# Moving half of the score matmuls behind the dense atoms of their slot in a fused attention and FFN block

## The edit

In slots 7, 15, 23 and 31 the scores are issued behind the slot's dense atoms instead of ahead of them. In slots 3, 11, 19 and 27, where the values follow the scores, nothing moves. Every list of the other engines, and every semaphore count, is as before.

```diff
                     if i % 8 == 1:
                         tail(s, i // 8)
-                    if i % 4 == 3:
+                    if i % 8 == 3:
                         next_scores(s, (i + 5) // 4)
-                    if i % 8 == 3:
                         values(s, i // 8)
                     for name, atom in PE_SLOTS[i]:
                         dense(s, name, atom)
+                    if i % 8 == 7:
+
+                        next_scores(s, (i + 5) // 4)
```

## What the kernel has to compute

```python
def block(x):                       # per batch: sa, ca, ga, sb, cb, gb from silu(c) @ wmod
    h = layernorm(x) * (1 + ca) + sa
    q, k, v = heads(h @ w_qkv.T)
    # causal, the last 256 keys, and the first 16 keys for everybody
    s = where(mask, q @ k.T / sqrt(32), -1e9)
    x = x + ga * (softmax(s) @ v @ w_out.T)
    h = layernorm(x) * (1 + cb) + sb
    s = h @ Win + bin                                  # 64 features
    g = sum(relu(s[..., None] * W1 + b1) * W2) + b2    # 16 hidden units for each
    return x + gb * (g @ Wout + bout)
```

## Baseline

| | before |
|---|---|
| median of 3 runs | 3613.21 us |
| profiled execution's own time | 3616.04 us |
| its span | 3614.3 us |
| granted TensorE clock, mean | 0.993 |
| TensorE busy (matmuls) | 3568.6 us, 99% |
| VectorE busy | 2383.0 us, 66% |
| ScalarE busy | 2362.4 us, 65% |
| GpSimd busy | 1581.4 us, 44% |
| TensorE's share of the chain that ended last | 94% |
| idle before L1003's weight loads (DN0, DN1), ended by VectorE's L839 | 23.0 us, 65 times |
| idle before VectorE's L796, ended by the scores | 650.9 us, 374 times |

### One profiled run, no edit

How to read it: one execution, slowest core, us unless ns; L and a number is a source line. 1 busy time by engine, 2 the same in 40 slices (tenths; PEclk the granted TensorE clock), 3 DMA queues, 4 the chain that set the end, 5 groups by cost and what they waited for, 6 DMA issues and landing times.

```text
span 3614.3 us, 114899 instructions
## 1 busy us (share of the span) xinstructions
PE 3568.6 (99%) x44191; PEld 2313.2 (64%) x44191; DVE 2383.0 (66%) x7844; ACT 2362.4 (65%) x6846; POOL 1581.4 (44%) x4168
## 2 busy tenths in 40 slices
PE   8999999999999999999999999999999999999997
PEld 6666666666666666666666666666666666666664
DVE  4676666666666666666766766766766766666664
ACT  2667667666666666666666666666666676676664
POOL 3444444444444444444434444444444444444443
PEclk9999999999999999999999999999999999999998
DMA  4212122122222122122122122222122121221121
GB/s 170 66 58 74 58 70 74 58 64 72 66 65 72 56 66 80 56 66 70 50 82 70 51 73 65 65 73 65 58 79 66 57 74 58 70 74 59 64 72 33
DMA packets 222067, 245.59 MB, mean 68 GB/s; under 512 B 50945, under 2 KB 149249, under 8 KB 221522
## 3 DMA queue, kind: packets, MB, share of 16 engines
q1 hardware_dynamic: 221522, 238.22, 21.0%
HBM read 168.20 MB, written 35.82 MB: 56 GB/s over the span
## 4 chain that ended last, share of the span: by engine, by line
PE 94%; DVE 2%; issue 2%; POOL 1%; ACT 1%; SPq 0%; DMA 0%; POOLq 0%; DVEq 0%; ACTq 0%
PE d_bank L985 25%; PE pt_bank L1074 13%; PE d_bank L993 12%; PE d_bank L989 11%; PE s_bank L1017 10%; PE pv_bank L1099 10%; PE d_bank L996 3%; PE pv_bank L1102 3%; PE d_bank L1003 3%; PE d_bank L978 2%; PE d_bank L1000 1%; PE pt_bank L1081 1%; PE s_bank L953 1%; DVE s_bank L796 0%; DVE tmp L839 0%
## 5 line engine op out<-in xcount | busy, mean ns | idle before, releaser
L667 ACT ACTIVATE pts<-pt_bank 128x512 f32<-128x512 f32 (+1 forms) x1024 | 596.0, 582 | 1043.6 <-PE pt_bank L1074 1036.4
L985 PE MATMUL d_bank<-ht,wqkv 128*128 128x256 f32 x4160 | 1096.5, 385 | 1.3 <-ACT ht L577 1.3
L530 POOL TENSOR_SCALAR_AFFINE_SELECT pts<-pts 128x256 f32<-128x256 f32 x896 | 390.1, 435 | 1575.6 <-ACT pts L667 1575.6
L599 ACT ACTIVATE probs<-probs,negm 128x272 f32<-128x272 f32 (+1 forms) x2052 | 1038.4, 508 | 45.4 <-DVE negm L814 45.4
L985 PEld LDWEIGHTS d_bank<-ht,wqkv 128*128 128x128 f32 x4160 | 721.2, 191 | 240.3 <-issue 182.0
L796 DVE COPY_PREDICATED s_bank<-beyond,s_bank 128x512 f32<-128x512 int8 x448 | 310.9, 694 | 577.8 <-PE s_bank L1017 575.9
L814 DVE CUSTOM_DVE_ANT_0 probs<-s_bank,mask_none 128x272 f32<-128x272 f32 x1664 | 633.8, 437 | 14.3
L1074 PE MATMUL pt_bank<-ident,probs 128*128 128x128 f32 x3968 | 618.5, 277 | 10.0 <-ACT tails L625 10.0
L1074 PEld LDWEIGHTS pt_bank<-ident,probs 128*128 128x128 f32 x3968 | 468.3, 141 | 244.5 <-issue 181.8
L532 POOL TENSOR_SCALAR_AFFINE_SELECT pts<-pts 128x256 f32<-128x256 f32 x1024 | 453.5, 443 | 231.0 <-ACT pts L667 231.0
L993 PE MATMUL d_bank<-wo,ot 128*128 128x512 f32 x1040 | 518.1, 601 | 1.2 <-DVE tmp L839 1.2
(11 more groups left out here) (105 smaller groups left out, 3679.1 us busy)
## 6 DMA issues: line engine op xcount, KB each, us to landing
xin<-in_x SPq DMA_DIRECT2D x66, 512.0 KB, 5.1
x<-in_x SPq DMA_DIRECT2D x66, 512.0 KB, 4.0
out<-x SPq DMA_DIRECT2D x66, 512.0 KB, 2.9
xt<-in_x_t SPq DMA_DIRECT2D x64, 512.0 KB, 3.6
kw<-kw SPq DMA_DIRECT2D x64, 512.0 KB, 4.1
rts<-scr_r SPq DMA_DIRECT2D x1024, 32.0 KB, 1.9
scr_r<-rinvt SPq DMA_DIRECT2D x1024, 1.0 KB
spread<-scr_s SPq DMA_DIRECT2D x64, 256.0 KB, 3.2
```

Source lines behind the costliest of these rows:

```text
L530: pool.affine_select(out=pair[:, :, FAR, :], in_=pair[:, :, DIAG, :], compare_op=ALU.is_ge, fill=0.0, base=-1, pattern=[[0, 2], [-1, P]], ...
L599: act.activation(probs[:, h, lo:KEPT], probs[:, h, lo:KEPT], ACT.Exp, scale=-1.0, bias=negm[:, tile, h:h + 1], accum_out=sums[:, tile, h:h ...
L667: act.activation(pts[:, h:h + 2, lo:3, :], pt_bank[:, :].rearrange("p (a b n) -> p a b n", a=2, b=2)[:, :, lo - 1:2, :], ACT.Copy).then_in ...
L985: return pe.matmul(bk[:, gi * CH:(gi + 1) * CH], wqkv[:, k, col:col + P], ht[:, par, k, :], start=k == 0, stop=k == KD - 1)
```

## Expected

The prediction took TensorE, busy for 99% of the span, to bound the kernel: 3613 us plus 55 us of waiting before DN0 less 10 us gained at three seams gives 3658 us, with a range of 3642 to 3670 us.

## Timing with the edit

Change in run time: +1.8%.

The kernel with the change takes 3676.84 us (median; 3676.42 to 3680.07), the one before 3613.2 us beside it: ratio 1.0176, 95% interval 1.0163 to 1.0189. That is 63.6 us slower, outside the predicted range on the slow side. The granted clock is 0.994 after and 0.993 before, so it has no part in it. Executions of one kernel fall into two groups about 3 us apart (of the kernel before, 3612.53 to 3614.7 us at a mean clock of 0.994 and 3615.76 to 3616.47 us at 0.993; the one profiled before is of the slower group), so small differences are known to about 3 us only.

The account below looks back on a forecast made before the run.

Parts of the forecast that it names:

- TensorE bounds the kernel and cannot make up a wait: Whole kernel: TensorE is busy for 99% of the span, so savings and waits on it both show in the time.
- The wait before DN0: Slot 15's later scores delay VectorE's reading of OP1's bank; TensorE stands still about 0.86 us in each of 64 steps, 55 us.
- The other three seams: Slots 7, 23 and 31: each moved seam gains about 0.05 us, 192 times, 10 us in all.
- The part that was borrowed from the values: Transpositions behind 32-wide work take 0.66 us instead of 0.60; scores were assumed to cost them the same 0.06 us.
- In slots 7, 23 and 31 VectorE and ScalarE have room for that.: In these slots VectorE and ScalarE can absorb scores that are ready later by the slot's dense atoms; no added wait.
- The sum: Whole kernel: 3613 us plus 55 us for slot 15 less 10 us at the other seams, 3658 us.
- The way to the other side: DN0 not held by the bank reading: four seams gain 256 times 0.05 us, about 3600 us; faster by over 0.2%: chance 0.07.

## Looking back

### Why the prediction was right in direction and fell short in size

(A launch is 64 steps of 32 slots each. OP1 is an output projection, DN0 the FFN's down projection that takes the same PSUM bank after it; a tail is the packed prefix probabilities of eight heads, transposed by TensorE and copied out by ScalarE; a seam is the place where other work follows the scores on TensorE.)

The main cause of the measured 63.6 us is that the scores of slot 15 come 0.86 us later, and that TensorE's next use of OP1's PSUM bank, DN0, hangs on them by VectorE's program order: copy, four row maxima, and only then the reading of the bank. With slot 15 alone changed the kernel took 54.7 us more; with the whole change and the reading moved ahead of the row maxima, 59.8 us of the 63.6 went away.

- **TensorE bounds the kernel and cannot make up a wait.** Right. Where one of the two waits was taken away alone, it came off the time in full: 0.944 us in each of 64 steps is 60 us, and 59.8 us went; 0.285 us is 18.2 us, and 18.4 us went.
- **The wait before DN0, 0.86 us a step and 55 us in all.** Right in mechanism and size. The stretch from slot 14's transpositions to slot 18's is 0.843 us a step longer, and slot 15 alone cost 54.7 us. The wait itself is larger, 0.944 us (4.988 less the 4.044 us that the interval takes when the bank is read first); the difference is the seam's gain, which ends in the wait, as was said.
- **The other three seams, in slots 7, 23 and 31, gain 10 us.** Right. With the wait in slots 8 to 12 left out of the sum, they gain 0.055, 0.040 and 0.047 us a step, 9 us. The part that was borrowed from the values, that transpositions behind 32-wide work take 0.66 us and not 0.60, holds behind scores too: they take 0.66 us after the change. The stretch with a slot's dense atoms became 0.104 us shorter when they went ahead of the scores. The Trainium skill, TensorEngine Tiling (Array Packing), section Key Properties, says that a change of the tiling mode drains TensorE; the trace agrees that there is a cost at the seam, and shows that it depends on what follows, 0.10 us before a projection and 0.05 to 0.06 before transpositions.
- **"In slots 7, 23 and 31 VectorE and ScalarE have room for that."** This step failed, for slot 7. Slots 23 and 31 did have room: with only these two changed the kernel took 4.0 us less. Slot 7 had not. The tail's copy on ScalarE stood behind an exponential, the copy of the queries (0.58 us), a relu (0.59 us) and another exponential, and had about 0.05 us to spare before it would hold up slot 10's transpositions, which reuse its bank. The scores' delay reached it as 0.34 us (it ended 3.71 us after slot 8's transpositions began instead of 3.37), through the first exponential behind slot 7's scores, which ScalarE takes in the very next slot. The loss is 0.285 us a step (0.258 in slots 8 to 10 and 0.026 in slots 10 to 12), 18 us. With only slot 7 changed the kernel took 17 us more, where the gain alone would have given 3 us less; with the whole change and the copy of the queries put behind the tail it took 18.4 us less than with the change alone.
- **The sum.** 54 us for slot 15, 9 us gained at the others and 18 us for the tail make 63 us. The prediction's 45 us lack only the last term, and its upper bound of 3670 us left no place for a second wait of a third of the first one's size.
- **The way to the other side**, DN0 not held by the reading and a gain of 13 us, did not happen. With both waits cured the kernel takes 3601.22 us, 12.8 us less than before (15.7 us by the sum over the steps). That this meets the 13 us so closely is in part luck: the four seams gain 0.19 us a step, 12 us, and another 3 us come from the 0.05 us a step by which the reading of the bank held DN0 already before the change.

### What to carry to other kernels

When a producer is moved later by d, follow every chain behind it through each engine's program order up to the next time that the bottleneck engine needs something back, and write down the slack at each such place. Low mean utilization (ScalarE 65%) says nothing of it: a copy with about 0.05 us to spare cost 18 us and a reading of a bank with nothing to spare 54 us, while the move itself gained 9 us at the three other seams. Slack is counted up to the moment at which the held instruction could start, not to the one at which it does: the copy ended 0.20 us ahead of the transpositions, but 0.15 us of that lies between the two even when the copy holds them. A job that frees a buffer belongs ahead of jobs that wait for a later result; if the order of the producer changes, the consumers' lists have to change with it.

### What the runs showed of the hardware

- The first matmuls after 32x32 score matmuls lose about 0.10 us if they are a projection, and 0.05 to 0.06 us if they are 128-column transpositions. The loss before a projection is the same for 256- and 512-column atoms (0.102 to 0.104 us in slots 7, 15, 23 and 31).
- An engine's order is kept even across an idle time in which a later job could have run. With the change alone VectorE idled for 2.35 us up to its copy, and the reading of OP1's bank, which stands behind the copy, came 3.17 us after the scores' start; put ahead of the copy it came 0.11 us after the scores' start. The Trainium skill, Perfetto Trace Analysis, section Tensor Engine Instruction (MATMUL, LD_WEIGHTS), calls ScalarE, VectorE and GpSimd strict first-in first-out; the trace agrees.
- The waits view named the wrong job of the right engine. Its row for the transpositions' weight load and the exponentials (L599) has 104.3 us in 207 waits; with the tail's copy moved ahead of the copy of the queries it fell to 74.9 us in 145, so 29.4 us in 62 waits of it were slot 10's, which do not need the exponential that ran last but the tail's copy behind it. Where a released instruction follows several jobs of one engine, the bank that it reuses says more than the name in the row.
